# Attention front of a gated block on one core: keys by batch, a fifth score bank, norms on ScalarE, some row maxima a step earlier

## The edit

The loop is gone: eleven steps are written out, and each engine sorts the units of a step by a table of places with an offset of its own. The fifth score bank comes from one of the two transpose banks; sums are turned within PV's own bank. Keys are projected, split, stored to DRAM and loaded by batch into one of two key tiles, which serves maxima and scores both; there is no `k_max`. Queries are stored to DRAM in two parts and loaded from there into one of three tiles. Twelve of the 32 maxima of a chunk are taken a step earlier (SE; SF for the first chunk). x is loaded by chunk, the shared weights at step 5. Norms are applied on ScalarE, four of eleven routing steps run on GpSimd, and the rounding of the shared weights starts in the last step that has scores.

```diff
-PLACES = { "SA": (1, 1, 2, 2, 3, 3, ...), "PV": (7, 10, 18, 20), "MT": (20,), ... }
+FRONT = { "SA": (4.28, 4.59, ...20 places), "MT": (16.74,), "MD": (19.95,), }
+BACK = { "ST": (0, 1, ... 19), "PV": (7.56, 12.07, 17.8), "PC": (3.34, 8.6, 13.29), ... }
+EARLY = { ..., "SE": (17.94, 18.46, ...12 places), }
+PREV = { "PV3": (-1,), "PC3": (-1,), "OT3": (2.84,), "NM3": (-1,), ... }
...
-        T0, T1, M, PV = ps("T0"), ps("T1"), ps("M"), ps("PV")
-        S = [ps(f"S{i}") for i in range(4)]
+        T0, M, PV = ps("T0"), ps("M"), ps("PV")
+        RING = 5
+        S = [ps(f"S{i}") for i in range(RING)]
...
-            with eng.Fori(0, B - 2) as b:
+                for q in range(-2, NCH + 1):
+                    step(q)
...
-                sp.dma_start(x_sb[:, 0:2 * CHUNK_TILES, :], x_t[:, 0:2 * CHUNK_TILES, :]).then_inc(x_loaded, 16)
+                load_x(0, 1, x_loaded[0])
...
-                for part, src in enumerate((kh, kl, kh)):
-                    for j in range(HALF_PAIRS):
-                        sp.dma_start(stacks[j::HALF_PAIRS, QUAD * part:QUAD * (part + 1)]...
-                sp.wait_ge(k_stacked, 16 * 3 * HALF_PAIRS)
+                def store_keys(b):
+                    sp.wait_ge(kh_ready, b + 1)
+                    sp.dma_start(key_rows[0, :, :, b, :]..., raw(kh[:])).then_inc(k_stored, 16)
...
+                def load_keys(b):
+                    if b >= 2:
+                        sp.wait_ge(st_done, 20 * 2 * (b - 1))
+                    sp.wait_ge(k_stored, 32 * (b + 1))
+                    for part, src in enumerate((0, 1, 0)):
+                        sp.dma_start(raw(k_st[b % 2][QUAD * part:QUAD * (part + 1), :])..., key_rows[src, :, :, b, :]...
...
-                            sp.dma_start(raw(q_st[k][QUAD * part:QUAD * (part + 1), c * HALF_PAIRS + j, :]),
-                                         raw(src[QUAD * j:QUAD * (j + 1), c, :])).then_inc(q_loaded[k][c], 16)
+                def store_queries(e, c): ...
+                def load_queries(e, c): ...
...
-                            last = v.tensor_scalar(xn[:, u, :], row(e, u), mv[:, u, 0:1], rstd[:, u:u + 1],
-                                                   ALU.subtract, ALU.mult)
+                            last = s.activation(xn[:, u, :], x_sb[:, e * CHUNK_TILES + u, :], ACT.Identity,
+                                                bias=nb[:, u:u + 1], scale=rstd[:, u:u + 1])
...
-                            mm(bank[:, 0:2 * KP], q_st[1 - k][0:ROWS, p, t * P:(t + 1) * P],
-                               k_max[:, p, :], start=True, stop=True
+                            mm(bank(q, kind, u)[:, 0:2 * SK], q_st[chunk % 3][0:ROWS, p, t * P:(t + 1) * P],
+                               k_st[chunk // 2 % 2][0:ROWS, keys_of(p)[2]], start=True, stop=True).then_inc(sa_done, 1)
...
+                        if q == NCH - 1 and kind == "ST" and u % 4 == 3 and u < 16:
+                            high_weights(2 * (u // 4))
```

More of the change, by code:

```diff
@@ L18 @@
 EPS = 1e-5
-PLACES = {
[7 rows of a table removed]
-}
[L32 to L62, removed]
@@ L65, in bank_holders @@
[L65 to L79, removed]
+EARLY = {
[3 rows of a table added]
+}
@@ new lines, with step_events @@
+SPLIT = 12
+LATER = {
[7 rows of a table added]
+}
+def step_events(q, chunks, engine):
+    tables = []
+    if 0 <= q + 2 < chunks:
+        tables.append({kind: places for kind, places in EARLY.items() if (kind != "SE" or q > -2)
+                       and (kind != "XL" or -2 < q < chunks - 3)})
+    if 0 <= q + 1 < chunks:
+        tables.append(FRONT)
+    if 0 <= q < chunks:
+        tables.append(BACK)
+    if 0 <= q - 1 < chunks:
+        tables.append(PREV)
+    placed = [(place, kind, u) for table in tables for kind, places in table.items() for u, place in enumerate(places)]
+    batches = chunks // 2
+    if q == -2:
+        placed += [(KEYS[kind][0], kind, 0) for kind in ("CT", "KB", "KS", "KW", "KL")]
+    if q == -1:
+        placed += [(KEYS[kind][b], kind, b) for kind in ("CT", "KB", "KS", "KW") for b in range(1, batches)]
+        placed += [(KEYS[kind][b], kind, b) for kind in ("VB", "VS") for b in range(batches)]
+        placed += [(KEYS["KL"][1], "KL", 1), (KEYS["VD"][0], "VD", 0)]
+        placed += [(place, "SF", u) for u, place in enumerate(KEYS["SF"])]
+    if q > 0 and q % 2 == 0 and q + 2 < chunks:
+        placed.append((1, "KL", q // 2 + 1))
+    if 0 < q < chunks and q % 2 == 0:
+        placed.append((1.5, "VD", q // 2))
+    return [(kind, u) for place, kind, u in sorted(placed, key=lambda e: e[0] + LATER[engine].get(e[1], 0))]
@@ new lines, in bank_of, with bank_table @@
+def bank_of(q, kind):
+    if kind in ("ST", "SA", "SE", "SF"):
+        return "S"
+    if kind in ("PV", "PV3", "VB"):
+        return "PV"
+    if q < 0 and kind in ("CT", "KB"):
+        return "S"
+    if q == -2 and kind == "Q1":
+        return "S"
+    if kind in ("W0", "W1", "Q0", "Q1", "RT"):
+        return "M"
+    if kind in ("CT", "KB", "N0", "N1", "X0", "XX", "C0", "C1", "MT"):
+        return "T"
+    return None
+def bank_table(chunks, ring):
+    table, last, turn = {}, {}, 0
+    for q in range(-2, chunks + 1):
+        for kind, u in step_events(q, chunks, "PE"):
+            bank = bank_of(q, kind)
+            if bank is None:
+                continue
+            at = 0
+            if bank == "S":
+                at, turn = turn % ring, turn + 1
+            table[q, kind, u] = at, last.get((bank, at))
+            last[bank, at] = q, kind, u
+    return table
@@ L182, in flamingo_block @@
         assert place["q_st1"] == place["q_st0"] + 4 * KC * 2 * SH
+        q_st.append(over("shared_w", 0, "q_st2", [ROWS + 2, PAIRS, CH], F32R))
+        at = PAIRS * CH
+        kf = over("shared_w", at, "kf", [P, 2, KP])
+        kh, kl = (over("shared_w", at + (2 * n + 1) * 2 * KP, f"k{n}", [P, 2, 2 * KP], F32R) for n in range(2))
+        assert at + 5 * 2 * KP <= KC * 2 * SH + HT * D
         wq_sb, wk_sb, wv_sb = (sb(n, [P, KC, H, HD]) for n in ("wq_sb", "wk_sb", "wv_sb"))
@@ new lines, in load_remaining_values @@
+                def load_remaining_values(b):
+                    after(sp, pv_done, 8 * b)
+                    sp.wait_ge(v_stored, 16 * (b + 1))
+                    for j in range(4):
+                        at = HALF * (j // 2) + 2 * (RP - REM) * (j // 2) + j % 2
+                        first = 8 * (j // 2) + j % 2
+                        sp.dma_start(v_rem[at:at + 2 * REM - 1:2, :, QUAD * j:QUAD * j + HV],
+                                     value_rows[b, :, first:first + 7:2, :]).then_inc(v_loaded, 16)
@@ new lines, in _ @@
+                for kc in range(KC):
+                    act.dma_start(wk_sb[:, kc], wk[:, kc * P:(kc + 1) * P, :].rearrange("h p d -> p h d")
+                                  ).then_inc(wk_loaded, 16)
+                act.dma_start(bk_sb[:], bk.rearrange("(c h) d -> (h d) c", c=2), allow_slow_non_contiguous=True
+                              ).then_inc(wk_loaded, 16)
+                act.dma_start(gates[:, 0:1], g_xattn.partition_broadcast(P)).then_inc(gates_loaded, 16)
+                act.dma_start(gates[:, 1:2], g_ffn.partition_broadcast(P)).then_inc(gates_loaded, 16)
@@ new lines, in keep_context, with keep_keys @@
+                def keep_context(b):
+                    act.wait_ge(ctxT_done, b + 1)
+                    s.copy(ctxT[:, :, b, :], bank(min(b, 1) - 2, "CT", b)[:, 0:2 * SK].rearrange("p (c k) -> p c k", c=2)).then_inc(ctxT_ready, 1)
+                def keep_keys(b):
+                    keys_bank = bank(min(b, 1) - 2, "KB", b)
+                    if b == 0:
+                        act.wait_ge(wk_loaded, 16 * (KC + 1))
+                    act.wait_ge(kT_done, 2 * b + 2)
+                    after(act, kl_ready, b)
+                    s.activation(kf[:, 0, 0:SK], keys_bank[:, 0:SK], ACT.Identity, bias=bk_sb[:, 0:1]).then_inc(kf_ready, 1)
+                    for cols, keys in ((slice(RP, KP), slice(0, P)), (slice(RP - REM, RP), slice(P, SK))):
+                        s.activation(kf[:, 1, cols], keys_bank[:, KP + keys.start:KP + keys.stop], ACT.Identity,
+                                     bias=bk_sb[:, 1:2]).then_inc(kf_ready, 1)
@@ L512, in high_weights, with high_down_weights, step @@
+                def high_down_weights():
                     act.wait_ge(st_done, 20 * NCH)
-                    for m in range(0, HT, 2):
-                        cols = slice(m * P, (m + 2) * P)
-                        s.copy(s12_hi[:, :, :, cols], s12[:, :, :, cols]).then_inc(s12_hi_ready, 1)
                     for m in range(0, HT, 4):
                         s.copy(s3_hi[:, m:m + 4, :], s3[:, m:m + 4, :]).then_inc(s3_hi_ready, 1)
-                def step(act, q, b, k, early, front, back, prev):
+                def step(q):
@@ L520, in step @@
                     n, e, r = q + 1, q + 2, q - 1
-                    events, banks = step_events(early, front, back, prev)
```

(171 more changed lines are left out.)

687 lines of the change are left out of this document (364 added, 323 removed), and 21 rows, old and new, of tables (EARLY, LATER, PLACES, PREV).

## The computation

```python
# x (4, 1024, 256), ctx (4, 154, 256), 16 heads of 16
q = einsum('bqe,hed->bhqd', layernorm(x), wq) + bq
k = einsum('bke,hed->bhkd', ctx, wk) + bk
v = einsum('bke,hed->bhkd', ctx, wv) + bv
attn = softmax(q @ k.T / 4)
x = x + tanh(g_xattn[0]) * ((attn @ v) @ wo + bo)
# then, with xn = layernorm(x): top 2 of 16 experts by sigmoid(xn @ router_w) + bias,
# x + tanh(g_ffn[0]) * (shared(xn) + routed(xn))
```

## Baseline

| what | value |
|---|---|
| time, three runs | median 977.5 us (976.18 to 977.52) |
| span of the profiled execution | 1,076.1 us |
| TensorE busy, its weight loads | 847.1 us (79%), 639.4 us (59%) |
| VectorE, ScalarE, GpSimd busy | 543.3 us (50%), 321.8 us (30%), 283.4 us (26%) |
| DMA | 117.09 MB, mean 109 GB/s |
| exponentials (L558, ScalarE) | 160 of 602 ns, 91.9 us busy |
| row maxima (L742, VectorE) | 256 of 481 ns, 110.2 us busy |

### Its profile

How to read it: one execution, slowest core, us unless ns; L and a number is a source line. 1 busy time by engine, 2 the same in 40 slices (tenths; PEclk the granted TensorE clock), 3 DMA queues, 4 the chain that set the end, 5 groups by cost and what they waited for, 6 DMA issues and landing times.

```text
span 1076.1 us, 15461 instructions
## 1 busy us (share of the span) xinstructions
PE 847.1 (79%) x4180; PEld 639.4 (59%) x4181; DVE 543.3 (50%) x1333; ACT 321.8 (30%) x608; POOL 283.4 (26%) x357
## 2 busy tenths in 40 slices
PE   5469889889889848839659938988947999999930
PEld 4136556556555536728548817866836888888820
DVE  3376657758758464504214302422375555555537
ACT  2015435445444533203113202312361222222200
POOL 3010101101101100560730370055061444444420
PEclk9868989999989978959769957998888999999975
DMA  7782853553552419621100210021161323333359
GB/s 134 187 225 59 235 142 103 133 139 106 132 141 89 139 40 331 118 79 59 54 25 19 83 49 24 0 98 39 51 90 50 98 97 97 97 97 97 97 165 333
DMA packets 123665, 117.09 MB, mean 109 GB/s; under 512 B 47855, under 2 KB 105319, under 8 KB 123623
## 3 DMA queue, kind: packets, MB, share of 16 engines
q1 hardware_dynamic: 114663, 97.67, 33.3%
q0 software_dynamic: 8960, 18.92, 5.2%
HBM read 57.06 MB, written 45.95 MB: 96 GB/s over the span
## 4 chain that ended last, share of the span: by engine, by line
PE 46%; issue 8%; DVE 4%; DMA 2%; SPq 1%; ACT 1%; DVEq 0%; POOL 0%; POOLq 0%; ACTq 0%
PE bank L1492 12%; PE bank L1493 12%; PE bank L1494 12%; PE bank L1565 6%; DVE w_lo L1411 2%; PE bank L1542 2%; PE bank L1558 2%; DMA w<-y_rows 1%; DVE x_sb L1400 1%; DVE x_sb L1475 1%; DMA y_rows<-ys,tile_home 0%; SPq L1148 0%; DMA xT<-xn2T_cols 0%; DVEq L1475 0%; ACT act_s L1260 0%
## 5 line engine op out<-in xcount | busy, mean ns | idle before, releaser
L1373 DVE TENSOR_TENSOR act_s<-act_s,bank 128x512 f32<-128x512 f32 x64 | 44.0, 687 | 203.5 <-ACT act_s L1260 156.7
L742 DVE TENSOR_REDUCE mx<-S 128x2 f32<-128x320 f32 x256 | 110.2, 481 | 26.2 <-PE S L905 26.1
L1221 POOL DMA_INDIRECT y_rows<-ys,tile_home x80 | 79.0, 987 | 133.7 <-DMA y_rows<-ys,tile_home 98.7
L1492 PE MATMUL bank<-xT_hi,s_hi 128*128 128x512 f32 x256 | 106.1, 414 | 9.9 <-issue 8.8
L1493 PE MATMUL bank<-xT_lo,s_hi 128*128 128x512 f32 x256 | 105.8, 413 | 9.8 <-issue 9.8
L1494 PE MATMUL bank<-xT_hi,s_lo 128*128 128x512 f32 x256 | 105.0, 410 | 7.5 <-issue 7.4
L558 ACT ACTIVATE probs<-S 128x512 f32<-128x512 f32 x160 | 91.9, 602 | 56.0 <-PE S L916 46.0
L1260 ACT ACTIVATE act_s<-bank 128x512 f32<-128x512 f32 x64 | 38.2, 598 | 231.8 <-remote 131.4
L1201 POOL DMA_INDIRECT slots_x<-w,idx x64 | 62.9, 982 | 162.2 <-DMA w<-xn_rows 140.8
L905 PE MATMUL S<-k_max,q_st 96*128 96x320 f32 x256 | 77.4, 368 | 24.8 <-DMA k_max<-stacks 18.8
L1492 PE MATMUL bank<-s_hi,act_hi 128*128 128x256 f32 x256 | 75.8, 296 | 25.7 <-issue 23.5
(11 more groups left out here) (161 smaller groups left out, 1628.3 us busy)
## 6 DMA issues: line engine op xcount, KB each, us to landing
slots_x<-zeros SPq DMA_DIRECT2D x8, 1280.0 KB, 5.5
xs<-slots_x SPq DMA_DIRECT2D x80, 128.0 KB
q_st<-qh SPq DMA_DIRECT2D x128, 64.0 KB, 2.5
w<-y_rows SPq DMA_DIRECT2D x16, 512.0 KB, 8.2
w<-in_L_ffn_routed_w_dram SPq DMA_DIRECT2D x4, 1792.0 KB, 16.6
x_sb<-in_x_dram SPq DMA_DIRECT2D x4, 1024.0 KB, 7.8
q_st<-ql SPq DMA_DIRECT2D x64, 64.0 KB, 2.0
xn_rows<-xn2c SPq DMA_DIRECT2D x8, 512.0 KB, 2.7
```

The costliest lines, as they stand in the source:

```text
L742: v.reduce_max(mx[:, t, :, p], S[banks[kind, u]][:, 0:2 * KP].rearrange("p (k i) -> p i k", i=2), AX).then_inc(sa_read, 1)
L1221: pool.indirect_dma_start(out=y_rows, out_offset=bass.IndirectOffsetOnAxis(ap=tile_home[i][:], axis=0), in_=ys[i][:], in_offset=None).then ...
L1492: mm(out_, lhs_hi, rhs_hi, start=start, stop=False)
```

## Timing with the edit

The edit saved 3.1% of the run time.

The changed kernel takes 946.5 us (median of 4 runs, 945.36 to 948.54) against 976.8 us (4 runs): ratio 0.969, 95% interval 0.9654 to 0.9726, some 30 us less. The profiled execution of the changed kernel spans 945.1 us and is thus as long as its timed runs; that of before is 99 us longer than its own. The second part of the kernel is the same code and is therefore not compared between these two traces; the first part, up to the issue of the first xT load, is.

What follows compares the result with a forecast made beforehand. The prediction took TensorE to bound the middle of the attention stage (busy 35.7 us of 40), with slack at the ends. Its terms gave 977.5 - 20 - 10 - 3 - 4 = 940 us, range 918 to 964.

Steps and rivals of the forecast that it cites:

- start, to the first exponential of chunk 1: Start of attention: keys projected, stored and loaded batch by batch without k_max, x put behind what is needed first; 20 us off.
- middle, chunk 1 to chunk 7: Middle of attention: fifth score bank, filler maxima and late sums close a third of idle time, 10 us; narrower scores, 3 us.
- end, from chunk 7 on: End of attention: rounding of the shared weights goes a step earlier, 4 us off.
- The step that failed: Middle of attention: TensorE idles 4.3 us in 40, about 30 us over 280 us, so no rearrangement can take much.
- the narrower scores: Middle of attention: scores for the maxima 308 wide instead of 320, 3.75% of 77.4 us, so 3 us off.
- The risk named: Attention chunks: norms and waits in ScalarE's order delay exponentials, 5 us more for each of eight chunks, near 995 us; slower 0.12.

## Looking back

### Why the sum was near and its terms were not

The forecast was 940 us, the time 946.5 us, but the terms of the sum were wrong in place and in size, and the errors nearly cancelled: that the sum came near was luck. Measured between the same moments in both traces, in us:

| stretch | forecast gain | measured gain |
|---|---|---|
| start, to the first exponential of chunk 1 | 20 | 6.0 |
| middle, chunk 1 to chunk 7 | 13 | 38.0 |
| end, from chunk 7 on | 4 | -14.7 |
| sum | 37 | 29.3 |

**The main cause** of the outcome lies in the middle steps, which fell from 40.6 to 34.1 us each, and two parts of the change carry 5.1 of these 6.5 us. The first is that a chunk's last sums are turned in the next step, among its scores: put back alone, the step is 36.5 us where the granted clock was 1.00 (and 38.5 us where it was 0.91). The second is the fifth score bank: taken away alone, it is 36.7 us. Undone together the step is 39.2 us, and of the gain in time nothing is left (ratio 1.0019 to the kernel before, interval 0.9988 to 1.005), since a longer end (60.7 us against 49.2) takes back what other parts still gain in the middle. The two remove different waits: with both undone TensorE waited 7.9 us in five steps on the chain of the sums and 6.5 us on score banks not yet read by an exponential, just as in the runs with one undone. The other two parts tried are smaller there: twelve maxima a step earlier 1.6 us a step, the norms on ScalarE 0.9 us. The four single figures, the sums at a clock of 1.00, add up to 7.5 us where 6.5 us were gained, so some of them overlap. How much each would bring if added alone to the kernel before was not tried.

The remaining 1.4 us fit the keys, whose new path no run undid. Before, TensorE waited for stacked keys and negated maxima in three of the five middle steps, 2.6 to 3.4 us each, and these steps took 40.8 to 42.3 us; the two steps without such waits took 39.1 us, as long as a step with sums and bank both undone (39.2 us). After, none of these waits is left. This is read from the trace and not shown by a run.

**The step that failed** is, said of the middle, "No rearrangement can take much there: 4.3 us idle in 40 is about 30 us". It took TensorE's busy time as work that must stay. Of 6.5 us gained a step, 3.8 us were idle time: I expected a third of it to go, and 18.9 of 22.2 us in five steps went. The other 2.7 us were busy time, of which I expected 0.4 us, the narrower scores. Busy time is no fixed sum: with four banks in place of five, the same 901 matmuls are busy 172.1 us instead of 167.3 us, at a granted clock of 1.00 in both. That waits are in part counted as busy time would fit this; it was not shown apart. The clock may have a part too: 0.97 was granted over the middle before and 1.00 after, by an estimate from these two and the 203 us about 1.2 us a step. It isn't needed for the loss: with sums and bank both undone 5.1 us a step were lost at a clock of 1.00.

The Trainium skill says under Perfetto Trace Analysis, "Identifying the Most-Contended Engine", that the busy share of matmuls is a poor measure of how near TensorE is to its limit, and that the share of weight loads, beside the arithmetic done per time, is a better one. This trace agrees with the first half: in the middle before, matmuls were busy 180.8 of 203.0 us (89%), and yet the change took 16% off that stretch. Weight loads were busy 115.5 us there (57%), and after 109.9 of 170.6 us (64%); how near the limit that is, no run here shows. The Trainium skill also says under Perfetto Trace Analysis, "Optimization Strategy", that gaps that repeat on the engine that should be full can mean too few buffers; the kernel with four banks agrees for one part of the gaps (6.5 us of waits for banks, ten in five steps), and the kernel with the sums put back shows a chain of dependences as another part (7.9 us).

**The start, 20 us forecast, 6 us measured.** The mechanism held at first: the wait of 15.3 us for the stacked keys went, and the first exponential came 15.5 us earlier. Then 9.5 us were given back. The change loads the output projection, its bias and the router's weights behind all else of the step before, at 65 to 70 us (before: at 16 to 18 us); VectorE scales that bias in its fixed order ahead of the maxima, and stood 9.7 us for it, and TensorE 9.3 us behind it. With these loads moved into an earlier pause of the queue, chunk 1 began 8.6 us sooner. The granted clock from 60 to 80 us was low with the wait and without it (0.59 and 0.57). I had read what the change moved to the front, and not what it thereby moved to the back.

**The end, 4 us gained forecast, 14.7 us lost.** I took rounding the shared weights among the last exponentials for work taken off the end. It was put into the order of ScalarE and VectorE where TensorE waits for their results: in the last step VectorE stood 11.6 us for the parts that ScalarE rounds. With the rounding moved back behind the scores, and the loads moved, that wait was gone, TensorE's waits there fell from 7.2 to 2.1 us, the last step took 25.6 us instead of 31.1, and the second part began 17.0 us sooner, of which 8.9 us were there before the last step. The end was still 6.6 us longer than before. That rest was not taken apart: late sums of the chunk before stand in the last step too, with no maxima left to fill its gaps, and both halves of the output projection now share one bank. At a granted clock of 0.50 eight of its matmuls took 3.75 us in the changed kernel; with the rounding and the loads moved they took 1.97 us at 1.00.

**The risk named** was that norms in ScalarE's fixed order would hold up the exponentials, some 5 us a step. It did not come: with the norms back on VectorE the middle steps were 0.9 us longer, not shorter. That kernel was 19 us slower in all than the changed one, mostly at the start and the end; why there, was not taken apart.

### What to carry to other kernels

A high busy share of TensorE is no bound on what a new order can gain: look at what TensorE waits for (a bank, a copy, a division), and whether another chunk's work can stand in that place. Where every engine has a fixed order, each thing moved forward moves something back; ask of the last loads of a phase which instruction waits for them and what is queued behind it. A filler that suits the middle of a pipeline can be a burden in its last step, where nothing waits to fill the gaps (here the end grew by 14.7 us), so its first and last steps need an order of their own.

### What the hardware showed that was not expected

A norm of 256 columns took ScalarE 592 ns, as long as its exponential of 512 columns out of a score bank (600 ns); on VectorE the norm had taken 503 ns. A power of 128x4 on GpSimd took 1.92 us instead of the 1.01 us that it took seven times before, where VectorE was subtracting tensors of 128x1024 at the same time:

```profile
340.42 1.92 POOL L564 TENSOR_TENSOR rstd<-ve,minus_half 128x4 f32<-128x4 f32 x1 [12.54 <-DVE ve L756]
```

```profile
340.25 4.62 DVE L788 TENSOR_TENSOR s_lo<-shared_w,s_hi 128x1024 fp32r<-128x1024 f32 x4
```

Both lines are of the kernel with the loads moved forward and the rounding moved behind the last scores, from the timelines of GpSimd and VectorE. Why the one slows beside the other was not tried.
